# Full 128x128 matmul shapes and two extra matmuls on zeros in the edge sweep of a graph network

## The edit

In the edge sweep, the bf16 matmul that adds P contracts over 128 rows instead of 48 (the added rows of both operands are zeros, set once), and comes after the four transposes instead of between them. The matmul of one row that subtracted BIG is gone: its constant goes into the first matmul's operand, which ScalarE prepares with one more activation. The type-count matmuls take 128 columns of weights instead of 8, and come after the four matmuls of the maximum. Between the two, two bf16 matmuls of 384 columns on zeros go into columns of the bank that nothing reads.

```diff
-        negbig_row = sb("negbig_row", [1, P], BF16)
-        ones_bf = sb("ones_bf", [1, P], BF16)
+        p_ring = sb("p_ring", [P, SLOTS * GROUP, P], BF16)
+        hot = sb("hot", [P, 2, GROUP * P], BF16)
+        streamed = sb("streamed", [P, 512 - 2 * GROUP * WINDOW], BF16)
+        miss_bias = sb("miss_bias", [P, 1])
...
+                pool.memset(miss_bias[:, :], -1.0 / P)
+                pool.memset(hot[:, :, :], 0.0)
+                pool.memset(streamed[:, :], 0.0)
+                pool.memset(p_ring[:, :, :], 0.0)
...
-                            nc.tensor.matmul(best.rearrange("p (t n) -> p t n", n=WINDOW), big_mat[:, :], select[:, b, :, 0, :],
-                                             start=True, stop=False, skip_group_check=True)
-                            nc.tensor.matmul(best, negbig_row[:, :], ones_bf[:, 0:GROUP * WINDOW], start=False,
-                                             stop=False, skip_group_check=True)
+                            nc.tensor.matmul(best.rearrange("p (t n) -> p t n", n=WINDOW), big_mat[:, :],
+                                             select_miss[:, b, :, :], start=True, stop=False, skip_group_check=True)
                             for t in range(GROUP):
                                 nc.tensor.matmul(best[:, t * WINDOW:(t + 1) * WINDOW], scanned_t[:, b, t, :],
                                                  select_f[:, b, t, :], start=False, stop=True, skip_group_check=True)
+                            for _ in range(2):
+                                nc.tensor.matmul(banks[6 + b][:, 2 * GROUP * WINDOW:], big_mat[:, :],
+                                                 streamed[:, :], start=False, stop=True, skip_group_check=True)
+                            for t in range(GROUP):
+                                types = t * PICK + 2 * WINDOW
                                 last = nc.tensor.matmul(
-                                    banks[6 + b][0:R, (GROUP + t) * WINDOW:(GROUP + t + 1) * WINDOW],
-                                    select[:, b, t, 2, 0:R], select[:, b, t, 1, :], start=False, stop=True,
+                                    banks[6 + b][:, (GROUP + t) * WINDOW:(GROUP + t + 1) * WINDOW],
+                                    select_pad[:, b, types:types + P], select[:, b, t, 1, :], start=False, stop=True,
                                     skip_group_check=True)
...
                                 nc.tensor.matmul(banks[slot][:, t * P:(t + 1) * P], rows[:, slot * GROUP + t, :], ident[:, :],
                                                  start=(t == 0), stop=False, is_transpose=True, skip_group_check=True)
+                            for t in range(GROUP):
                                 last = nc.tensor.matmul(banks[slot][:, t * P:(t + 1) * P], p_ring[:, slot * GROUP + t, :],
                                                         hot[:, c, t * P:(t + 1) * P], start=False, stop=True,
                                                         skip_group_check=True)
...
-                            nc.scalar.copy(select_f[:, c, :, :], select[:, c, :, 0, :]).then_inc(spread_ready, 1)
+                            nc.scalar.copy(select_f[:, c, :, :], select[:, c, :, 0, :])
+                            nc.scalar.activation(select_miss[:, c, :, :], select[:, c, :, 0, :], ACT.Identity,
+                                                 bias=miss_bias[:, :]).then_inc(spread_ready, 1)
...
-                            nc.vector.tensor_scalar(hot[:, b, :], rel_ring[:, k, :], iota_split[0:WINDOW * SPLIT, :], None,
+                            nc.vector.tensor_scalar(hot[0:WINDOW * SPLIT, b, :], rel_ring[:, k, :], iota_split[0:WINDOW * SPLIT, :], None,
                                                     ALU.is_equal).then_inc(hot_ready, 1)
```

More of the change, by code:

```diff
@@ L286, in _ @@
                 pool.memset(ones_row[:, :], 1.0)
-                pool.memset(ones_bf[:, :], 1.0)
-                pool.memset(negbig_row[:, :], -BIG)
                 pool.memset(big_mat[:, :], BIG)
+                pool.memset(miss_bias[:, :], -1.0 / P)
+                pool.memset(hot[:, :, :], 0.0)
+                pool.memset(streamed[:, :], 0.0)
+                pool.memset(p_ring[:, :, :], 0.0)
                 pool.memset(shift[:, :], 0.0)
@@ L571, in build_gnn @@
         reset_ring = take([SLOTS, GROUP * P], BF16)
-        p_ring = take([SLOTS * GROUP, P], BF16, WINDOW * SPLIT)
-        hot = take([2, GROUP * P], BF16, WINDOW * SPLIT)
         zc = take([2, GROUP * P])
@@ L578, in build_gnn @@
         scanned_t = take([2, GROUP, P])
-        select = take([2, GROUP, 3, WINDOW], BF16)
+        PICK = 3 * WINDOW
+        select_pad = take([2, GROUP * PICK + P - WINDOW], BF16)
+        select = select_pad[:, :, 0:GROUP * PICK].rearrange("p b (t c n) -> p b t c n", t=GROUP, c=3)
         select_f = take([2, GROUP, WINDOW])
+        select_miss = take([2, GROUP, WINDOW], BF16)
         rel_flat = rel_tab.rearrange("t e -> (t e)")
@@ L632, in step @@
                             for t, b in enumerate(tile_bases(SP, s)):
-                                sp.dma_start(p_ring[:, k * GROUP + t, :], p_tab[bass.ds(b * SPLIT, WINDOW * SPLIT), :]
+                                sp.dma_start(p_ring[0:WINDOW * SPLIT, k * GROUP + t, :], p_tab[bass.ds(b * SPLIT, WINDOW * SPLIT), :]
                                              ).then_inc(side_landed[k], 16)
@@ L747, in _ @@
                 def _(dve):
+                    nc.vector.memset(select_pad[:, :, GROUP * PICK:], 0.0)
                     def step(s, k):
```

## The program it belongs to

```python
# first layer (the one that the change touches)
x_i = x[dst]; x_j = x[src]
feat = jnp.concatenate([x_i, x_j - x_i], axis=-1)
h = mish(feat @ W1 + b1)
m = h @ W2 + b2
agg = jax.ops.segment_max(m, dst, num_segments=N_NODES)
agg = jnp.where(jnp.isneginf(agg), 0.0, agg)
y = (agg - mean) * jax.lax.rsqrt(var + BN_EPS) * gamma + beta
x = _layernorm(x + y)
# then three times: rgcn_conv(h, src, dst, edge_type, W, root, b), relu, + res
#   msg = xw[etype, src] / count(etype, dst);  agg = segment_sum(msg, dst);  agg + h @ root + b
```

## Where the time went without the edit

| | before |
|---|---|
| time, median of 3 runs | 4927.74 us |
| span of the profiled execution | 4925.0 us |
| PE busy | 3931.5 us (80%) |
| DVE busy | 2839.2 us (58%) |
| ACT busy | 1246.3 us (25%) |
| POOL busy | 3166.4 us (64%) |
| edge sweep in the span | about 130 to 1540 us |
| fp32 matmul with W2, L705 | 416 of 1089 ns |
| scan, L773 | 208 of 1221 ns |
| fp32 transpose of the gathered rows, L693 | 832 of 367 ns |
| bf16 matmul of 48 rows, L695 | 832 of 244 ns |

### One profiled run, no edit

How to read it: one execution, slowest core, us unless ns; L and a number is a source line. 1 busy time by engine, 2 the same in 40 slices (tenths; PEclk the granted TensorE clock), 3 DMA queues, 4 the chain that set the end, 5 groups by cost and what they waited for, 6 DMA issues and landing times. The chain is left out here.

```text
span 4925.0 us, 98764 instructions
## 1 busy us (share of the span) xinstructions
PE 3931.5 (80%) x18986; PEld 3003.8 (61%) x18986; DVE 2839.2 (58%) x11392; ACT 1246.3 (25%) x2978; POOL 3166.4 (64%) x3345
## 2 busy tenths in 40 slices
PE   4999999999996677777777777777776777777774
PEld 3666666666664566666666566666665666666663
DVE  5555555555556655555555555555554555555555
ACT  2444444444443211111111111111112111111113
POOL 1655555555551577777775677777774777777773
PEclk8666666666666777777776677767777677667776
DMA  4322222222222222222222222222222222222222
GB/s 135 82 70 73 72 72 72 72 72 72 72 72 35 77 56 56 56 56 56 56 56 51 68 56 56 57 56 56 56 56 62 58 56 56 56 57 56 56 56 76
DMA packets 357328, 313.43 MB, mean 64 GB/s; under 512 B 212384, under 2 KB 289198, under 8 KB 357294
## 3 DMA queue, kind: packets, MB, share of 16 engines
q0 software_dynamic: 106496, 218.32, 17.3%
q1 hardware_dynamic: 249122, 91.55, 7.6%
q10 hardware_dynamic: 1676, 3.20, 0.2%
HBM read 287.74 MB, written 24.83 MB: 63 GB/s over the span
## 5 line engine op out<-in xcount | busy, mean ns | idle before, releaser
L593 POOL DMA_INDIRECT rows<-h_tab,idx_stage x2496 | 2366.9, 948 | 985.5 <-issue 681.4
L1074 PE MATMUL bank<-arena,rows 128*128 128x128 f32 x4992 | 1201.4, 362 | 764.9 <-DMA rows<-h_tab,idx_stage 739.2
L1074 PEld LDWEIGHTS bank<-arena,rows 128*128 128x128 f32 x4992 | 891.9, 243 | 1003.4 <-DMA rows<-h_tab,idx_stage 924.3
L593 POOL DMA_INDIRECT rows<-q_tab,idx_stage x832 | 786.7, 946 | 700.5 <-ACT idx_stage L603 499.3
L1096 PE MATMUL bank<-arena,w_cur 128*128 128x128 f32 x4992 | 1133.1, 419 | 0.0
L1096 PEld LDWEIGHTS bank<-arena,w_cur 128*128 128x128 f32 x4992 | 1053.0, 321 | 9.2
L1162 DVE TENSOR_TENSOR acc<-acc,bank 128x16 f32 x2496 | 423.5, 170 | 852.0 <-PE bank L1096 601.1
L603 ACT CAST idx_stage<-src_c 128x4 int32 (+1 forms) x848 | 162.7, 193 | 2938.2 <-PE bank L1074 2691.9
L1143 DVE TENSOR_SCALAR arena<-iota_row,arena 128x128 f32<-128x128 f32 x2496 | 702.8, 359 | 22.8
L705 PE MATMUL bank<-arena,w2m 128*128 128x512 f32 x416 | 410.3, 1089 | 0.0
L677 PE MATMUL bank<-arena 128*128 128x16 f32 x1664 | 384.3, 308 | 0.0
(11 more groups left out here) (184 smaller groups left out, 3112.7 us busy)
## 6 DMA issues: line engine op xcount, KB each, us to landing
rows<-h_tab,idx_stage POOLq DMA_INDIRECT x2496
arena<-fac_tab SPq DMA_DIRECT2D x2496, 0.8 KB
arena<-reset_tab SPq DMA_DIRECT2D x104, 256.0 KB
arena<-p_tab SPq DMA_DIRECT2D x832, 12.0 KB
rows<-q_tab,idx_stage POOLq DMA_INDIRECT x832
arena<-rel_tab SPq DMA_DIRECT2D x208, 48.0 KB
arena<-rel_tab SPq DMA_DIRECT2D x624, 16.0 KB
h_tab<-arena SPq DMA_DIRECT2D x36, 256.0 KB, 2.3
```

The costliest lines, as they stand in the source:

```text
L593: pool.indirect_dma_start(rows[:, t, :], None, table, bass.IndirectOffsetOnAxis(ap=idx_stage[:, t:t + 1], axis=0)).then_inc(row_landed[t], 16)
L1074: last = nc.tensor.matmul(banks[c][:, t * P:(t + 1) * P], rows[:, slot * GROUP + t, :], onehot[:, c, t, :], start=(t == 0), stop=True, ski ...
```

## Timing with the edit

The edit saved 7.2% of the run time.

The changed kernel takes 4573.09 us (median of 4 runs, 4570.4 to 4575.17), the one before 4928.19 us beside it. The ratio is 0.928, with a 95% interval of 0.9266 to 0.9293: 355 us faster. The forecast was 4,690 us with a range of 4,570 to 4,925; the direction held and the time lies 3 us inside the lower edge of the range.

What follows compares the result with a forecast made beforehand. TensorE was taken to bound the edge sweep; -0.8 - 0.5 + 0.5 - 0.4 made -1.2 us a group, to 5.6 us, above GpSimd's floor, or -250 us over 208 groups. Predicted 4,690 us, range 4,570 to 4,925.

Steps and rivals of the forecast that it cites:

- TensorE bounds the sweep, GpSimd is next at 5.0 us a group: Edge sweep: TensorE, busy throughout, sets 6.8 us a group; GpSimd's 4 gathers with issue need 5.0 us.
- The issue time in it, 0.3 us a gather: GpSimd in the edge sweep: about 0.3 us of issue for each gather, beside 945 ns for the gather.
- If the alternation causes the gap, a pair falls to 0.22 us or less: Transpose-and-add pairs on TensorE: from 0.42 us at the higher clock level; four give back 0.8 us a group.
- The 16-column pairs give 0.5 us: Pairs alternating 128 and 8 columns of weights on TensorE: perhaps 0.5 us a group given back.
- The added columns cost 0.5 us: 768 columns added to TensorE's stream: 0.5 us a group over both clock levels.
- The higher clock is worth 0.4 us: Added columns fill TensorE's sparse stretch, so its clock stays high longer, not always: perhaps 0.4 us a group.
- -0.8 - 0.5 + 0.5 - 0.4, to 5.6 us, above GpSimd's floor: Sweep group: transpose-add pairs, 16-column pairs, added columns, clock; -1.2 us a group in all.
- The sum of -250 us: Whole edge sweep of 208 groups: -1.2 us a group makes -250 us.
- the few us allowed for the memsets: Allowance around the -250 us: give or take a few us for the memsets.
- The rival: Edge sweep: gaps stay, clock still alternates, columns cost 0.5 us in each of 208 groups: 5,030 us; slower given 0.17.

## Looking back

### Why the prediction was right in direction and short in size

The main cause of the 355 us is that the change ends the alternation between matmuls of different shape. Before, a transpose on 128 rows alternated with an add on 48 rows, and a maximum with 128 columns of weights with a count of 8. At each such switch the next weights were loaded only when their own matmul began, not while the one before it ran: at 2.4 GHz a pair of transpose and add took 0.42 us, and 0.17 us when both had the full shape and still alternated. The proof is a square of four kernels that all have the matmuls on zeros and lack the one-row matmul: full shapes grouped 4573 us, full shapes alternating 4569 us, part shapes grouped 4578 us, part shapes alternating 4927 us. Given the rest of the change, the new order or the full shapes alone are enough. In the kernel before, the new order alone, two added loop lines, gave 4616 us, 310 us less; the full shapes alone were not tried there. With the stream packed, GpSimd's gathers set the pace, at 5.06 us a group where 6.82 us were taken before.

This fits what the page "TensorEngine Tiling (Array Packing)" of the Trainium skill states under "Key Properties": "Mode switching requires drain", where a mode is a division of the array into tiles. No run here shows that an ordinary matmul of 48 rows, or of 8 columns of weights, counts as another mode; if it does, the trace agrees with that rule: 0.26 us from the 128-row transpose to the 48-row add, 0.12 us where the add has 128 rows. The page "TensorE: Matmul & The Clock Gate" of the Trainium skill says under "Step-by-step: what each phase is for" that the next weights load during the running matmul; the trace agrees for like shapes only (the load began 0.01 us after the transpose's start, and 0.26 us after it in the mixed stream).

Point by point:

- "TensorE bounds the sweep, GpSimd is next at 5.0 us a group": right. The sweep went to 5.06 us a group, 710 gathers in 900 us at 1.27 us each, with TensorE now waiting for rows. The issue time in it, 0.3 us a gather, was not what the cited row gives (182.3 us over 763 gathers, 0.24 us each, or 4.7 us a group); 0.28 us was measured.
- "If the alternation causes the gap, a pair falls to 0.22 us or less": right, 0.21 us in the changed kernel. It named the alternation of data type and shape as one; the shape is the part that counts, since alternating fp32 and bf16 in full shape costs nothing (a pair takes 0.17 us, the kernel 4569 us).
- "The 16-column pairs give 0.5 us": too small. Four pairs fell from 1.71 us (0.43 each) to 0.99 us at 2.4 GHz, of which the eight fp32 passes are 0.89 us and the four counts 0.10 us: 0.7 us.
- The removed one-row matmul had no term in the sum. At 2.4 GHz the kernel before took 0.26 us from the first matmul of BIG to the first maximum, with the one-row matmul between them, as the lines below show; the changed kernel takes 0.04 us (802.63 to 802.67). That is 0.2 us more, so at 2.4 GHz the small matmuls give back about 1.7 us a group and not 1.3.

```profile
1505.87 0.19 PE L672 MATMUL bank<-arena,big_mat 128*128 128x64 bf16 x1
1506.00 0.20 PE L674 MATMUL bank<-ones_bf,negbig_row 1*128 1x64 bf16 x1
1506.13 0.40 PE L677 MATMUL bank<-arena 128*128 128x16 f32 x2
```

- "The added columns cost 0.5 us": as work this was near (0.33 us at 2.4 GHz in the changed kernel, 0.48 us at mixed clock in the old one), as time it was wrong. Without them the changed kernel took 4568.69 us against 4573.09, and the old kernel with them 4925.22 against 4926.09. In the changed kernel they ran in time that TensorE had to spare behind GpSimd.
- "The higher clock is worth 0.4 us": the clock rose (0.69 to 0.88), but most of the gain did not come from it. The order alone made the old kernel 6.4% faster at an unchanged 0.69, and removing the zeros from the changed kernel lowered the clock to 0.79 at no loss. Only of the last 43 us, from the order alone to the whole change, is it open what the clock has in them.
- The step that failed is the size of the sum "-0.8 - 0.5 + 0.5 - 0.4, to 5.6 us, above GpSimd's floor". It gave -1.2 us a group where -1.76 was measured (6.82 to 5.06). The packing was sized at 1.3 us; the order alone already took 1.5 us off a group (6.82 to 5.29, 170 scans in 900 us). And the columns were charged to an engine that would no longer be the bound. The right end of the sum was GpSimd's floor itself, 5.0 to 5.1 us, or about 360 us over 208 groups.
- Some luck is in the distance. The charge for the columns and the gain from the clock nearly cancel, and the two errors with them. The sum of -250 us gives 4,678 us; the 12 us up to the 4,690 that was said are more than the few us allowed for the memsets, and have no other source. The range held by 3 us.

The rival was that the gaps stay and the columns cost 0.5 us in each group, which ends at 5,030 us. In the changed kernel the gaps did not stay. Where they do, in the old kernel with the zeros alone, the columns cost no time either: 4925 us.

### What to carry to other kernels

Look at the distance from start to start of neighbouring matmuls, and at whether the next weight load begins during the running matmul. Where small matmuls of different row or column counts alternate, group the like ones or pad them to one shape; here either was enough to bring TensorE below the next engine's pace. Once a bound engine gets more than a little faster, end the sum at the next engine's floor, and charge nothing for work that fits below it. And do not take a kernel's unchanged time as proof that a matmul is cheap when another engine sets the pace: read it in the stream. Filling TensorE to raise its clock is worth testing by itself: in the two kernels where that was done, the old one and the fully changed one, it raised the clock and did not shorten the time.

### What the runs showed of the hardware that was not expected

A part shape is not slow; the change of shape is. With the like matmuls side by side at 2.4 GHz, four adds on 48 rows last 0.40 us and four on 128 rows 0.39 us, but the matmul of 128 rows behind them starts 0.33 us after the first add in the one case and 0.22 us in the other. The changed kernel with its part shapes back, but still side by side, took 4578 us.

Three kernels whose streams have the same mixed shapes and different amounts of work take the same time: the one before (4926 to 4928 us, clock 0.69), the same with 768 more columns a group (4925 us, 0.75), and the changed one with shapes and order undone (4927 us, 0.71). Each has 132 scans between 200 and 1100 us, 6.82 us a group, and TensorE without a gap in its record. The added work was paid for by more time at 2.4 GHz. That a denser stream is granted the higher level more often, and so holds the group at one length, fits these rows, but why the balance is so exact was not tested.
